# Ternary weights made inside an unrolled attention stage, and two reordered hand-overs

## What was changed

The three sources are loaded in blocks of 128 rows at attention steps 5 to 16. ScalarE sums the eight blocks of w1 and w3 at steps 7 to 14, VectorE those of w2 at steps 15 to 20; TensorE adds the rows up at step 22, into a bank of the attention, and waits until VectorE has read it. ScalarE and VectorE decide w1 and w3 block by block at steps 24 to 32, VectorE decides w2 at steps 32 and 33. For this the attention steps are unrolled. At the mixer's end, attention steps stand ahead of mixer step 32 on SP, GpSimd and VectorE. The attention's own weights are loaded by ScalarE's queue within the mixer. In feed-forward 1 the copy and the squares of a group's last tile come at the end of ScalarE's step, ahead of `hidden_hi`, instead of at the start of the next.

```diff
 def mixer_into_attention(...):
     @block.sync
+        prepare, step = att.sync(sp)
+        prepare(BEGIN)
         mix, store = mixer.sync(sp)
-        run(mix, -4, 0)
-        prepare(0)
...
+        run(mix, -4, 3)
         loop(sp, mix, 4, 28)
...
         run(mix, 30, 31)
-        run(step, -3, -2)
+        run(step, -3, 0)
         run(mix, 32, 32)
-        run(step, -1, -1)
+        run(step, 1, 1)
         run(mix, 33, 33)
+        run(step, 2, 2)
         store(30)
-        run(step, 0, 0)
         store(31)
-        run(step, 1, 2)
+        run(step, 3, 4)
         mixer.all_rows(sp)
-        beside(sp)
-        run(step, 3, 3)
-        loop(sp, step, 4, 26)
-        run(step, 26, 33)
+        for n in range(5, 34):
+            run(step, n, n)
+            beside(sp, n)
     @block.gpsimd
-        run(step, -3, -3)
+        run(step, -3, -2)
+        prepare(WO)
+        run(step, -1, 0)
         run(mix, 32, 32)
-        run(step, -2, -2)
-        prepare(WO)
-        run(step, -1, -1)
+        run(step, 1, 1)
         run(mix, 33, 33)
-        run(step, 0, 3)
-        loop(pool, step, 4, 26)
-        run(step, 26, 33)
+        run(step, 2, 33)
     @block.scalar
-        run(mix, -4, 3)
-        loop(act, mix, 4, 28)
+        run(mix, -4, -1)
+        for i in range(WO):
+            att.load_weights(act, i)
+            run(mix, i, i)
+        loop(act, mix, WO, 28)
+        att.load_weights(act, WO)
...
+        for n in range(1, 34):
+            run(step, n, n)
+            beside_scalar(act, n)
     @block.vector
-        run(step, -3, -2)
+        run(step, -3, 0)
         run(mix, 32, 32)
-        run(step, -1, 3)
-        loop(dve, step, 4, 26)
-        run(step, 26, 33)
+        for n in range(1, 34):
+            run(step, n, n)
+            beside_vector(dve, n)
     @block.tensor
-        run(step, -2, 3)
-        loop(pe, step, 4, 26)
-        run(step, 26, 33)
+        run(step, -2, 0)
+        for n in range(1, 34):
+            run(step, n, n)
+            beside_tensor(pe, n)

+TERNARY_LOADS = {5: [(0, 0)], 6: [(0, 1)], 7: [(0, 2)], 8: [(0, 3)], 9: [(1, 0)], 10: [(1, 1)], 11: [(1, 2)], 12: [(1, 3)],
+                 13: [(2, 0), (2, 1), (2, 2)], 14: [(2, 3), (2, 4), (2, 5)], 15: [(2, 6), (2, 7), (2, 8)], 16: [(2, 9), (2, 10)]}

+    def sum_block(act, i, j):
...
+        nc.scalar.activation(signs, stage[i][:, j * M:(j + 1) * M], ACT.Abs, accum_out=rows[:, i, j:j + 1])\
+            .then_inc(summed, 1)
+    def totals(pe, tiles):
+        pe.wait_ge(summed, 8)
+        pe.wait_ge(summed2, last // 2 + 1)
+        pe.wait_ge(att.q_copied, tiles)
+        nc.tensor.matmul(total, ones[:, :], rows[:, :, :].rearrange("p i c -> p (i c)"), start=True, stop=False)
+        nc.tensor.matmul(total[:, 14:15], ones[0:rest, :], last_rows[0:rest, :], start=False, stop=True)\
+            .then_inc(totalled, 1)
+    def below_block(act, i, j):
...
+        nc.scalar.activation(signs, stage[i][:, j * M:(j + 1) * M], ACT.Sign, bias=bounds[:, 0, i:i + 1])\
+            .then_inc(signed, 1)
+        act.wait_ge(signed, n + 1)
+        if n >= 2:
+            act.wait_ge(decided, n - 1)
+        nc.scalar.activation(below[n % 2], signs, ACT.Relu, scale=-1.0).then_inc(below_done, 1)
+    def decide_block(dve, i, j):
...
+        nc.vector.scalar_tensor_tensor(flat(targets[i])[:, c], stage[i][:, c], bounds[:, 0, i:i + 1], below[n % 2],
+                                       ALU.is_gt, ALU.subtract).then_inc(decided, 1)
+    def decide_blocks(dve, c):
...
+        nc.vector.tensor_scalar(to, stage[2][r, cols], bounds[r, 1, 2:3], None, ALU.is_lt).then_inc(below2_done, 1)
+        dve.wait_ge(below2_done, c + 1)
+        nc.vector.scalar_tensor_tensor(flat(targets[2])[r, cols], stage[2][r, cols], bounds[r, 0, 2:3], to,
+                                       ALU.is_gt, ALU.subtract).then_inc(decided2, 1)
+    def beside_scalar(act, n):
+        if 7 <= n <= 14:
+            sum_block(act, *divmod(n - 7, 4))
+        if 24 <= n <= 31:
+            below_block(act, *divmod(n - 24, 4))
+    def beside_vector(dve, n):
+        if n == 4:
+            clear(dve)
+        if 15 <= n <= 20:
+            sum_blocks(dve, n - 15)
+        if n == 22:
+            set_bounds(dve)
+        if 25 <= n <= 32:
+            decide_block(dve, *divmod(n - 25, 4))
+        if n >= 32:
+            for c in range(3 * (n - 32), 3 * (n - 31)):
+                decide_blocks(dve, c)
+    def beside_tensor(pe, n):
+        if n == 22:
+            totals(pe, n + 2)
+            totals_read(pe)

 # feed-forward 1
-        copied_at = {6: (1, 0), 11: (1, 1), 17: (1, 2), 0: (2, 3)}
+        copied_at = {6: (1, 0), 11: (1, 1), 17: (1, 2)}
...
                     gate_act(n, m, u)
                     if m in norm_at:
                         x_hi(n + 1, norm_at.index(m), 1 - u)
+                z_out(n - 1, 3)
+                squares(n - 1, 3)
                 hidden_hi(n, MT - 1, u)
```

More of the change, by code:

```diff
@@ L66 @@
                         "first_scores_read scores_read sums_read")
-AttentionStage = namedtuple("AttentionStage", "sync gpsimd scalar vector tensor steps rows_stored weights")
+AttentionStage = namedtuple("AttentionStage", "sync gpsimd scalar vector tensor steps rows_stored load_weights weights "
+                            "spare spare_free bankD q_copied")
 def token_mixer(nc, sb, ps, sem, qk_dram, vt_dram, ident_dram, rden_dram, h_dram, SEQS=128):
@@ L513, in attention, with load_weights @@
     s = {n: sem(n) for n in names}
-    FIRST, FROM, TO, LAST = -5, 4, (TILES - 5) // 2 * 2, TILES + 2
+    FIRST, FROM, TO, LAST = -5, 6, (TILES - 5) // 2 * 2, TILES + 2
+    def load_weights(eng, i):
+        if i < KT:
+            eng.dma_start(wstage[:, i, :], wqkv_dram[i * P:(i + 1) * P, :]).then_inc(w_in[i], 16)
+        else:
+            eng.dma_start(wostage[:, :].rearrange("p (r n) -> p r n", r=R),
+                          wo_dram.rearrange("(r p) n -> p r n", p=P)).then_inc(wo_in, 16)
     def weights_low(eng, i):
@@ L534, in prepare @@
         def prepare(i):
-            if i < KT:
-                sp.dma_start(wstage[:, i, :], wqkv_dram[i * P:(i + 1) * P, :]).then_inc(w_in[i], 16)
-            elif i == KT:
+            if i <= KT:
+                load_weights(sp, i)
+            else:
                 for dst, name in consts:
                     sp.dma_start(dst[:], const[name]).then_inc(c_in, 16)
-            else:
-                sp.dma_start(wostage[:, :].rearrange("p (r n) -> p r n", r=R),
-                             wo_dram.rearrange("(r p) n -> p r n", p=P)).then_inc(wo_in, 16)
         def load(t, u):
@@ L1049, in tensor @@
         return prepare, step
-    return AttentionStage(sync, gpsimd, scalar, vector, tensor, (FIRST, FROM, TO, LAST), rows_stored, KT)
+    return AttentionStage(sync, gpsimd, scalar, vector, tensor, (FIRST, FROM, TO, LAST), rows_stored, load_weights, KT,
+                          (wostage, wstage), (w_ready, KT + 1), bankD, s["qT_copied"])
 def attention_alone(nc, pre, *args, beside=None):
@@ L1066, in _ @@
             prepare, step = stage.sync(sp)
-            for i in range(BEGIN + 1):
+            for i in range(WO):
                 prepare(i)
+            prepare(BEGIN)
+            prepare(WO)
             loop_pairs(sp, step, *stage.steps)
@@ L1099, in _, with mixer_into_attention @@
             loop_pairs(pe, step, *stage.steps)
-def mixer_into_attention(nc, ctx, mixer, att, beside):
+def mixer_into_attention(nc, ctx, mixer, att, beside, beside_scalar, beside_vector, beside_tensor):
     block = ctx.enter_context(nc.Block())
@@ L1118, in _ @@
     def _(sp):
+        prepare, step = att.sync(sp)
+        prepare(BEGIN)
         mix, store = mixer.sync(sp)
-        prepare, step = att.sync(sp)
-        run(mix, -4, 0)
-        prepare(0)
[L1123 to L1127, removed]
-        prepare(WO)
-        run(mix, 3, 3)
-        prepare(BEGIN)
+        run(mix, -4, 3)
         loop(sp, mix, 4, 28)
@@ L1195, in _ @@
         run(mix, 32, 32)
-        run(step, -2, 3)
-        loop(act, step, 4, 26)
-        run(step, 26, 33)
+        run(step, -2, 0)
+        for n in range(1, 34):
+            run(step, n, n)
+            beside_scalar(act, n)
     @block.vector
@@ L1228, in _, with load_ternary @@
         run(mix, 32, 32)
-        run(step, -2, 3)
-        loop(pe, step, 4, 26)
-        run(step, 26, 33)
-def load_ternary(sp, src, stage, arrived):
+        run(step, -2, 0)
+        for n in range(1, 34):
+            run(step, n, n)
+            beside_tensor(pe, n)
+def load_ternary(eng, src, stage, arrived, j):
     P = 128
     K, M = src.shape
[L1238 to L1242, removed]
@@ L1245, in ternary_weights @@
-def ternary_weights(nc, sources, stage, arrived, targets, scales, counts):
-    P = 128
[L1250 to L1301, removed]
@@ new lines, in load_ternary, with ternary_weights, clear, sum_blocks @@
+    rows = min(P, K - j * P)
```

(92 more changed lines are left out.)

## The computation

```python
h = tok(x)                                   # mixer: softmax attention over time, 128 sequences
h = h + attn0(layernorm(h), wq, wk, wv, wo)  # 32 heads of 16, rope, causal, 4096 rows of 512
h = h + ffn0(layernorm(h), w1, w3, w2)       # ternary weights, hidden 1365
h = h + attn1(layernorm(h), ...)             # 16 heads of 32, ALiBi
h = h + ffn1(layernorm(h), ...)              # fp4 weights, hidden 1408, rms norm at the end

def ternary_quant(w):                        # of each of w1, w3 (1365x512) and w2 (512x1365)
    s = mean(abs(w))
    return clip(round(w / s), -1, 1) * s

def ffn1(x):
    gate_up = einsum('bsx,ox->bso', x, dequant(gate_up_packed, gate_up_scales))
    y = (silu(gate) * up) @ w_down.T
    return y / sqrt(mean(y * y, axis=-1) + 1e-6)
```

## The kernel as it stood

| | before |
|---|---|
| median of 3 runs | 2493.54 us (2490.48 to 2497.46) |
| the profiled execution | 2493.78 us, span 2491.8 us |
| TensorE matmul busy | 2250.9 us (90%) |
| VectorE busy | 1665.3 us (67%) |
| ScalarE busy | 1494.0 us (60%) |
| GpSimd busy | 995.2 us (40%) |

### One profiled run, no edit

The page is one execution under the profiler, slowest core; times in us unless marked ns, Lnnn a source line. Parts: engine busy times, 40 slices in busy tenths (PEclk is TensorE's granted clock), DMA queues, the critical chain, the costliest instruction groups (busy, mean ns, idle before and its releaser), DMA issues. The chain is left out here.

```text
span 2491.8 us, 42193 instructions
## 1 busy us (share of the span) xinstructions
PE 2250.9 (90%) x13188; PEld 1132.3 (45%) x13188; DVE 1665.3 (67%) x2917; ACT 1494.0 (60%) x2374; POOL 995.2 (40%) x1002
## 2 busy tenths in 40 slices
PE   7999999987999993699999994999986999999997
PEld 2333333334666661344444442666652344444443
DVE  6666666655788875555566733666647888888873
ACT  4566666665777775255555523776744666666663
POOL 1222222246777770012223411444434555555552
PEclk9999999998999996799999997999998999999999
DMA  5544444425222210212222212222211111111101
GB/s 145 150 131 129 130 131 135 125 77 187 64 71 68 63 60 17 65 45 74 91 68 92 78 43 93 85 76 77 87 52 40 34 44 42 43 47 43 43 26 51
DMA packets 144176, 194.62 MB, mean 78 GB/s; under 512 B 32549, under 2 KB 76165, under 8 KB 144058
## 3 DMA queue, kind: packets, MB, share of 16 engines
q1 hardware_dynamic: 117754, 160.10, 21.1%
q10 hardware_dynamic: 26304, 33.04, 4.6%
HBM read 125.17 MB, written 42.21 MB: 67 GB/s over the span
## 5 line engine op out<-in xcount | busy, mean ns | idle before, releaser
L338 DVE TENSOR_REDUCE tm_negmax<-tm_s 128x1 f32<-128x512 f32 x512 | 323.6, 679 | 166.2 <-PE tm_s L381 165.9
L300 ACT ACTIVATE tm_prob<-tm_s 128x1024 f32<-128x1024 f32 x256 | 257.7, 1023 | 134.9 <-PE tm_s L401 130.3
L2217 PE MATMUL f_part<-f_xhi,gu 128*128 128x512 f16 x704 | 268.9, 382 | 14.5 <-DVE f_firstg L2113 3.9
L2217 PE MATMUL f_part<-f_xlo,gu 128*128 128x512 f16 x704 | 268.3, 381 | 0.0
L418 PE MATMUL tm_o<-tm_prob,tm_vt 128*64 128x512 f32 x1024 | 257.1, 623 | 0.0
L2239 PE MATMUL f_pz<-dn,f_ghi 128*128 128x512 f16 x704 | 215.2, 381 | 24.7 <-ACT f_zc L2070 24.7
L2007 POOL TENSOR_TENSOR f_firstg<-f_firstg,f_secondg 128x512 f32<-128x512 f32 x88 | 150.7, 1712 | 196.7 <-DVE f_secondg L2113 196.7
L381 PE MATMUL tm_s<-tm_qk 96*128 96x512 f16 x512 | 199.6, 392 | 13.0 <-DMA tm_qk<-tm_xs 12.5
L261 POOL TENSOR_TENSOR tm_hn<-tm_nd,tm_rows 128x1024 f32<-128x1024 f32 x32 | 75.7, 2366 | 308.2 <-DMA tm_rows<-rden 308.2
L401 PE MATMUL tm_s<-tm_qk 98*128 98x512 f16 x512 | 194.8, 384 | 2.7 <-DMA tm_qk<-tm_mrow 2.7
L963 PE MATMUL a_bankB<-a_wo,a_yThi 128*128 128x512 f16 x512 | 156.8, 389 | 4.4 <-DVE a_yTlo L886 4.3
(11 more groups left out here) (190 smaller groups left out, 5683.9 us busy)
## 6 DMA issues: line engine op xcount, KB each, us to landing
tm_qk<-tm_xs SPq DMA_DIRECT2D x384, 64.0 KB, 2.1
tm_xqk<-in_qk ACTq DMA_DIRECT2D x32, 512.0 KB, 3.9
a_hin<-h SPq DMA_DIRECT2D x64, 256.0 KB, 2.7
a_hres<-h SPq DMA_DIRECT2D x64, 256.0 KB, 3.0
h<-a_hout SPq DMA_DIRECT2D x64, 256.0 KB, 2.5
f_hin<-h SPq DMA_DIRECT2D x64, 256.0 KB, 2.7
f_hres<-h SPq DMA_DIRECT2D x64, 256.0 KB, 2.8
tm_vt<-in_vt ACTq DMA_DIRECT2D x32, 256.0 KB, 2.9
```

What stands on the lines that cost most here:

```text
L300: nc.scalar.activation(prob[b][:, 2 * h:2 * h + 2, :], s2[:, i % 2, :, :], ACT.Exp, scale=SCALE).then_inc(exp_done, 1)
L338: nc.vector.tensor_reduce(negmax[u][:, m:m + 1], s1[:, p % BANKS, :], AX.X, ALU.max, negate=True).then_inc(s1_read, 1)
L2217: last = nc.tensor.matmul(part[q % BANKS][:, :], (gate, up)[which][:, j, m * P:(m + 1) * P], xparts[x][u][:, j, :], start=x == 0, stop=x == 1)
```

## Timing with the edit

Change in run time: -2.4%.

| | before | after |
|---|---|---|
| median | 2493.76 us (4 runs) | 2432.69 us (2428.92 to 2435.23, 4 runs) |
| ratio, 95% interval | | 0.9757 (0.9741 to 0.9772) |
| the profiled execution's span | 2491.8 us | 2428.5 us |
| TensorE busy | 2250.9 us (90%) | 2243.3 us (92%) |
| VectorE busy | 1665.3 us (67%) | 1666.4 us (69%) |

What follows compares the result with a forecast made beforehand. TensorE was taken to stand still while the ternary weights are made, and to wait on loads, the mixer's end and group boundaries. 31 + 12 + 4 + 12 - 10 = 49 us off 2493.5 gives 2445 us, range 2427 to 2468.

Steps and rivals of the forecast that it cites:

- The removed block: After the first attention: TensorE's 36.8 us standstill for ternary weights goes, VectorE's w2 tail of about 10 us stays; 31 us gained.
- The spread loads: In 600:640: the 8.4 MB burst fills the DMA engines and costs TensorE time; twelve steps carry the loads, 12 us gained.
- The mixer's end: In 560:580 TensorE loses 6 us; attention steps ahead of the mixer's last waits should return 4 us.
- The copy at group ends: Last feed-forward: copying f_zc ahead of the f_prod wait returns most of TensorE's 2.54 us at 7 boundaries, 12 us net.
- The added work: Steps 24 to 31: added passes, ScalarE 2.4 us, VectorE 1.5, fill both helpers; 10 us lost, with sums and totals stop.

## Looking back

### Why the forecast held, and which of its terms were off

A gain of 49 us was forecast, down to 2445 us; 61 us were measured, within the stated range. The main cause is as forecast: TensorE no longer stands still while the ternary weights are made. With only that work put back into a block of its own the kernel took 2459.8 us against 2432.7, and the gap from the last attention output to feed-forward 0 went from 12.6 to 47.1 us. That is 27 of the 61 us. The other parts, each undone alone, cost 17.3 us (the loads in one burst), 16.3 us (the copy at group ends) and 3.1 us (the order at the mixer's end), 63.8 us with the first, so the parts nearly add up to the whole. The forecast had the four sources of gain right, took two of them (the loads and the copy) some 3 us too small each, and put the cost of the added work at about twice what was measured.

- **The removed block, 31 us forecast.** It took in a tail of passes over w2, put at about 10 us and partly hidden. Measured: the gap shrank by 34.5 us and the last tile grew by 4.8 us, 29.7 us together. The end of the stage in the changed kernel is set by VectorE: TensorE's last matmul ends at 945.0, the last decision at 954.5. That tail is what remains to be hidden.
- **The spread loads, 12 us forecast.** The stretch from the first attention output to the 14th became 14.9 us shorter, and with all loads in one burst again it grew by 15.5 us and the kernel by 17.3 us. The forecast added up what TensorE's busy time lacked in two windows, some 11 us, and named the lower clock there, granted at 0.82 and 0.84, but put no more than 1 us to it: the profile has 235 matmuls in these 40 us against 354 in an ordinary 40 us, which by our estimate is 13.4 us of work not done.
- **The mixer's end, 4 us forecast.** The first attention output came 6.1 us sooner, but 2.0 us of that lie before the mixer's last matmul, within the spread of kernels with the same code there. Undoing the order moved the output back by about 5 us in the traces and the kernel by 3.1 us in the medians, whose intervals overlap. With the order undone the output came at 591.8 us, against 591.1 before, so loading the attention's own weights from ScalarE's queue gained nothing there; whether it cost something was not tried apart.
- **The copy at group ends, 12 us forecast.** It was worth 15.4 us by the traces and 16.3 us when undone. The forecast took off a share for the scaling that comes later; TensorE's waits for scaled parts grew by only 4.2 us, while that for the copied sums fell from 24.7 to 5.8 us.
- **The added work, -10 us forecast.** This step of the forecast, that full helper engines would pass a good part of their load on to TensorE, had the wrong size. The sums of w1 and w3 cost nothing that shows: their stretch, the one from the first output to the 14th, took 150.2 us with and without them. The seventeen tiles after it, with the sums of w2, the totals and the decisions of w1 and w3, took 4.4 us more than the same tiles with the work left to a block (201.5 against 197.1; 199.3 to 202.5 in four kernels that carry this work). The passes were not smaller than forecast: ScalarE's two took 2.8 us a step (2.4 forecast) and VectorE's 1.6 to 1.9 (1.5). A tile took 11.6 us, not 11.1, so ScalarE, busy 30.3 of 40 us without them, had 2.8 us to spare in each. Where ScalarE was fullest, 36.6 of 40 us busy, TensorE still worked 37.9 us, against 39.4 without the added passes, and the new wait of TensorE on ScalarE there came to 1.3 us in 50 us. That the passes stand at the end of a step, behind the work that TensorE waits for, is a likely reason; no run moved them.
- **Not in the forecast.** Feed-forward 0 and attention 1 together came out 2.3 us shorter. That is no more than the scatter: in the four kernels with one part undone, which have the same code there, they took 862.6 to 867.6 us, against 864.9 and 867.2.

The clock gave nothing back at the removed block: TensorE is idle for 18.5 us there even now, and the clock is granted at 0.50 (1.2 GHz) before feed-forward 0 begins, as before. The Trainium skill, TensorE: Matmul & The Clock Gate, Part 1, tells of a gate with half and full rate that follows how busy the array has been; both kernels' rows at this place agree (0.50 in the idle stretch).

### What to carry to other kernels

A small preparation made between barriers, almost all of it by helper engines, costs nearly its full length while TensorE stands: here a block of 36.8 us made the gap 34.5 us longer. Cut into passes of 1 to 2 us behind each step of a stage whose helpers are 76 to 81% busy, it cost here 4.4 us in the steps and 4.8 us on the last tile. Look next at two cheap orders: bulk loads ahead of small ones on the same queue (one burst: 17 us), and a copy that frees a bank standing behind a wait that it has nothing to do with (15.4 us over seven boundaries). In the last step of this stage VectorE had no slack to hide the work in: 4.8 us on the last tile and passes of 5.5 us behind it. Moving some of them to earlier steps is the next thing to try; no run did.

### What the runs showed of the hardware

Behind a burst, issuing itself became slow: the 19 loads of the burst took the SP queue 16.45 us to issue, 0.87 us each, where spread over the steps a load's issue took 0.44 us in the median. In the kernel before, the tile's load that followed the four large ones took 6.73 us to issue, against 0.33 us for the one ahead of them:

```profile
602.74 6.73 SPq L549 DMA_DIRECT2D a_hin<-h  x1
```

That the queue was full is a likely reason, which no run shows. Within the burst the profile shows 371 to 431 GB/s most of the time. The Trainium skill, Perfetto Trace Analysis, section "Roofline", puts the ceiling of one core's 16 DMA engines at about 435 GB/s; the 431 GB/s here agree.
